# Horizon attention block with feed-forward on 8 cores: the third block's product in another PSUM bank, the last band in four banks, and a new order of issue

**Trace summary.** One profiled execution on the slowest core, in us unless ns is written; L12 is line 12 of the kernel. 1 busy time (PEld: TensorE's weight loads), 2 busy tenths in 40 slices (PEclk: granted clock), 3 DMA queues, 4 the chain that ended last, 5 costly groups with the idle time before them and its releaser, 6 DMA issues.

```text
span 200.1 us, 3921 instructions; the slowest of 8 cores (197.8 to 200.1 us)
## 1 busy us (share of the span) xinstructions
PE 172.9 (86%) x1450; PEld 103.5 (52%) x1450; DVE 154.4 (77%) x215; ACT 149.1 (74%) x117; POOL 137.9 (69%) x97
## 2 busy tenths in 40 slices
PE   7829999869919919999889999997899999989991
PEld 7505654433411413444247545432683789878990
DVE  3399689899999999999999899889955595045302
ACT  2169999959899999999999999999899145200020
POOL 4779999389999999999999799949961000000101
PEclk9985699997975996999999999999999999999999
DMA  4997039839999181000000740000183003600000
GB/s 114 182 313 236 11 75 186 197 89 189 197 242 302 47 231 51 3 0 5 0 0 3 184 130 29 0 2 5 39 174 132 0 0 89 210 20 29 0 0 26
DMA packets 14787, 18.74 MB, mean 94 GB/s; under 512 B 1424, under 2 KB 11952, under 8 KB 14768
## 3 DMA queue, kind: packets, MB, share of 16 engines
q1 hardware_dynamic: 14336, 17.97, 36.4%
q10 hardware_dynamic: 432, 0.52, 0.9%
HBM read 12.98 MB, written 5.51 MB: 92 GB/s over the span
## 4 chain that ended last, share of the span: by engine, by line
PE 40%; DVE 29%; issue 14%; DMA 8%; SPq 4%; DVEq 1%; ACT 1%; POOL 1%; POOLq 0%; ACTq 0%
DVE ring L629 14%; PE lg_ps L896 14%; PE turn_ps L943 4%; PE sum_ps L1058 4%; DVE now_ps L679 3%; PE sum_ps L960 3%; DMA band<-band_scratch 3%; SPq L410 3%; DMA now<-features 2%; PE sum_ps L842 2%; PE now_ps L862 2%; PE lt_ps L1072 2%; DVE E_ L670 2%; DVE lg_sb L621 2%; PE turn_ps L854 1%
## 5 line engine op out<-in xcount | busy, mean ns | idle before, releaser
L573 POOL TENSOR_TENSOR ring<-past,now 128x896 f32<-128x896 f32 (+7 forms) x64 | 125.4, 1997 | 6.4 <-DMA now<-features 3.7
L442 ACT ACTIVATE ring<-ring,posb 128x2048 f32<-128x2048 f32 (+7 forms) x64 | 117.3, 1894 | 2.4 <-POOL ring L573 2.2
L629 DVE TENSOR_TENSOR ring<-past,now_ps 128x1152 f32<-128x1152 f32 (+7 forms) x64 | 79.8, 1277 | 2.6 <-PE now_ps L862 0.8
L896 PE MATMUL lg_ps<-ring,small 128*32 128x512 f32 (+14 forms) x512 | 67.3, 631 | 2.8 <-ACT ring L442 2.8
L583 POOL TENSOR_TENSOR rstd<-ve,minus_half 128x1 f32<-128x1 f32 x8 | 4.4, 551 | 49.2 <-DVE ve L752 49.2
L896 PEld LDWEIGHTS lg_ps<-ring,small 128*32 128x32 f32 x512 | 12.8, 115 | 25.2 <-issue 17.4
L910 PE MATMUL lt_ps<-ident,lg_sb 128*128 128x128 f32 x64 | 11.0, 297 | 7.2 <-DVE E_ L670 7.1
L910 PEld LDWEIGHTS lt_ps<-ident,lg_sb 128*128 128x128 f32 x64 | 7.3, 150 | 17.4 <-issue 16.8
L1058 PE MATMUL sum_ps<-w,hT 128*128 128x256 f32 x64 | 14.9, 381 | 0.0
L451 ACT ACTIVATE th<-lt_ps,half_bias 128x256 f32<-128x256 f32 x16 | 7.4, 464 | 9.9 <-PE lt_ps L910 9.8
L748 DVE BATCH_NORM_STATS2 stats<-sum_ps 128x6 f32<-128x256 f32 x8 | 3.4, 431 | 12.6 <-PE sum_ps L1058 11.3
(11 more groups left out here) (131 smaller groups left out, 222.5 us busy)
## 6 DMA issues: line engine op xcount, KB each, us to landing
band<-band_scratch SPq DMA_DIRECT2D x8, 512.0 KB, 5.3
past<-features SPq DMA_DIRECT2D x4, 512.0 KB, 10.6
band_scratch<-E_ SPq DMA_DIRECT2D x4, 512.0 KB, 13.0
band_scratch<-E_ SPq DMA_DIRECT2D x14, 128.0 KB, 2.4
w<-w1T SPq DMA_DIRECT2D x1, 1024.0 KB, 7.3
w<-w2T SPq DMA_DIRECT2D x1, 1024.0 KB, 12.1
past<-features SPq DMA_DIRECT2D x4, 256.0 KB, 6.5
now<-features SPq DMA_DIRECT2D x4, 224.0 KB, 10.9
```

The costliest lines, as they stand in the source:

```text
L442: nc.scalar.activation(v, v, ACT.Gelu, bias=posb[:, u:u + 1]).then_inc(gelu_done, 1)
L573: nc.gpsimd.tensor_tensor(to, before, at, ALU.subtract).then_inc(diff_pool, 1)
L629: nc.vector.tensor_tensor(to, before, at, ALU.subtract).then_inc(diff_dve, 1)
L896: ins = nc.tensor.matmul(lg_ps[r % 2][32 * hg:32 * hg + 32, :].rearrange("p (h t) -> p h t", h=HPG)[:, :, lo:P], wlog[:, s, :], ring[:, g ...
```

**Old kernel.**

- time, median of 3 runs (lowest to highest): 202.24 us (202.0 to 202.7)
- the profiled execution: its own time: 201.89 us
- its span, slowest core (all cores): 200.1 us (197.8 to 200.1)
- mean granted TensorE clock, all cores: 0.931 to 0.946
- busy: TensorE products / VectorE / ScalarE / GpSimd: 172.9 / 154.4 / 149.1 / 137.9 us
- instructions: 3921

**Reference program.**

```python
strain = disp_win - disp[:, :, :, None, :]            # (B, 16, 512, 64, 16)
fused = strain @ strain_fused_w.T + strain_fused_b    # 16 -> 32
bond_feats, damage_feats = fused[..., :BD], fused[..., BD:]
bond_logits = (gelu(bond_feats + rel_pos_emb @ pos_proj_w.T) @ bond_out_w.T)[..., 0]
damage = sigmoid((gelu(damage_feats) @ damage_out_w.T)[..., 0] + damage_out_b)
logits = where(cmask, bond_logits - damage * 10.0, -inf)
weights = softmax(logits)                             # over the 64 places
out = einsum('bhtw,bhtwd->bhtd', weights, val_win)    # values of the same window
x = layernorm(x + out.reshape(B, T, C) @ c_proj_w.T)
x = layernorm(x + gelu(x @ ternary(W1).T + b1) @ ternary(W2).T + b2)
```

**Patch.** It has three parts. (1) The third block (b = 2) accumulates its second product in the right half of `lg_ps[0]` instead of `sum_ps` (`feed_bank`), so the last block's attention sum no longer waits for it, and its norm comes behind the last block's first norm (`NORM_ORDER`); `feed_out` is issued in quarters instead of halves. (2) The last block's four band pieces get four banks and four places in the ring, which is idle by then (`band_bank`, `turned`); pieces 0 and 2 are copied by VectorE, 1 and 3 by ScalarE (`late_band`); each half of its band is loaded as four transfers of 32 rows, two from SyncE's queue and two from ScalarE's, each of 96 of the 128 places (`last_rows`, `load_last`). (3) All order tables are new, with `BEAT` 8, `project_now` gets a place of its own (`NOW_AT`), and 11 instead of 20 `keep_warm` calls are left.

```diff
-EXP_AT = (36, 48, 40, 124)
-BAND_AT = ((44, 52, 52, 180), (56, 56, 56, 192), (60, 64, 60, 204), (68, 68, 68, 216))
-COPY_AT = ((48, 56, 92, 188), (56, 60, 92, 220), (60, 64, 96, 236), (68, 68, 112, 244))
-WEIGH_AT = ((52, 64, 60, 208), (64, 68, 64, 212), (68, 72, 84, 248), (72, 72, 88, 252))
-TURN_ATTN_AT = (80, 80, 116, 276)
-PROJECT_AT = (80, 80, 120, 280)
-TOKENS_AT = (88, 92, 208, 304)
-HIDDEN_AT = ((96, 104, 224, 312), (96, 108, 228, 320), (100, 108, 232, 324), (104, 108, 236, 336))
-FEED_AT = ((104, 108, 240, 340), (112, 108, 260, 348))
-BEAT = 4
-FILL_AT = (296, 316, 328, 336, 344, 348, 360, 380, 384, 392, 404, 484, 512, 520, 540, 544, 548, 552, 556, 560)
+EXP_AT = (81, 100, 87, 36)
+BAND_AT = ((115, 119, 103, 45), (124, 123, 110, 48), (130, 130, 118, 55), (157, 138, 132, 58))
+COPY_AT = ((104, 118, 135, 52), (110, 127, 139, 50), (129, 131, 149, 60), (139, 139, 157, 56))
+WEIGH_AT = ((149, 132, 114, 57), (150, 139, 130, 62), (160, 142, 137, 63), (164, 149, 138, 65))
+TURN_ATTN_AT = (169, 154, 144, 67)
+PROJECT_AT = (173, 168, 148, 68)
+TOKENS_AT = (197, 189, 159, 73)
+HIDDEN_AT = ((205, 192, 163, 80), (207, 192, 168, 81), (211, 193, 170, 82), (212, 199, 172, 85))
+FEED_AT = ((216, 207, 181, 83), (225, 208, 194, 86), (225, 218, 198, 90), (229, 219, 199, 92))
+BEAT = 8
+NOW_AT = (75, 225, 346)
+FILL_AT = (517, 524, 527, 530, 531, 536, 537, 538, 539, 540, 544)
+LOAD_AT = (549, 553)
...
+NORM_ORDER = (0, 1, 2, 3, 4, 6, 5, 7)
...
             if b == TB - 1:
-                return now_ps[:, HPG * (n % 2):HPG * (n % 2 + 1), :].rearrange("p h t -> p (h t)")
+                if n >= 2:
+                    return (turn_ps, lg_ps[1])[n - 2][:]
+                return now_ps[:, HPG * n:HPG * (n + 1), :].rearrange("p h t -> p (h t)")
             return turn_ps[:]
+
+        def turned(b, n):
+
+            return ring[:, 0, HPG * n:HPG * (n + 1), :] if b == TB - 1 else pt_sb[:, n % 2, :, :]
...
+        def feed_bank(b):
+
+            return lg_ps[0][:, C:2 * C] if b == TB - 2 else sum_ps[:, 0:C]
...
+        def load_rows(b, part, rows, places):
+
+            return (band[rows, part, places, :].rearrange("p s h -> p (s h)"),
+                    scratch[b % 2, rows, (part * BAND + places.start) * SLOTH:(part * BAND + places.stop) * SLOTH])
+
+        def last_rows(part, q):
+
+            return load_rows(TB - 1, part, slice(q * QUAD, (q + 1) * QUAD), slice(q % 2 * QUAD, q % 2 * QUAD + W + QUAD))
...
-                    sp.dma_start(band[:, part, :, :].rearrange("p s h -> p (s h)"),
-                                 scratch[b % 2, :, part * BAND * SLOTH:(part + 1) * BAND * SLOTH]).then_inc(band_in[part], 16)
+                    if b == TB - 1:
+                        for q in range(P // QUAD // 2):
+                            sp.dma_start(*last_rows(part, q)).then_inc(band_in[part], 16)
+                    else:
+                        sp.dma_start(*load_rows(b, part, slice(0, P), slice(0, BAND))).then_inc(band_in[part], 16)
...
+            def load_last(part):
+
+                act.wait_ge(skew_out[(TB - 1) % 2][part], 32 * (TB // 2))
+                act.wait_ge(pt_full, HG * (TB - 2) + 2 * part + 2)
+                for q in range(P // QUAD // 2, P // QUAD):
+                    act.dma_start(*last_rows(part, q)).then_inc(band_in[part], 16)
+
+            def late_band(n):
+                act.wait_ge(pt_full, HG * (TB - 1) + n + 1)
+                nc.scalar.copy(turned(TB - 1, n).rearrange("p h t -> p (h t)"), band_bank(TB - 1, n)).then_inc(pt_act, 1)
...
                 if b == TB - 1:
-                    pe.wait_ge(diff_dve, ALL)
-                    wait(pe, pt_evac, HG * b + n - 1 if n >= 2 else 0)
+                    if n < 2:
+                        pe.wait_ge(diff_dve, ALL)
+                    elif n == 2:
+                        pe.wait_ge(h_gelu, 2 * b)
+                    else:
+                        pe.wait_ge(lg_evac, ALL // GRP)
...
             def feed_out(b, n):
-                y = sum_ps[:, 0:C]
-                pe.wait_ge(h_gelu, 2 * b + n + 1)
+                y = feed_bank(b)
+                pe.wait_ge(h_gelu, 2 * b + n // 2 + 1)
+                if n == 0 and b == TB - 2:
+                    pe.wait_ge(lg_evac, ALL // GRP - 1)
                 if n == 0 and b < TB - 1:
                     feed_bias(b)
-                for f in range(4 * n, 4 * n + 4):
+                for f in range(2 * n, 2 * n + 2):
                     ins = nc.tensor.matmul(y, hT[:, f, :], w2[:, f, :], start=False, stop=(f == FC - 1))
-                if n:
+                if n == 3:
                     ins.then_inc(f2_full, 1)
...
+                for b in listed(step, NOW_AT):
+                    project_now(b + 1)
                 if step in units:
-                    g = step // BEAT
-                    if g % UNITS == UNITS - LEAD - 1 and g // UNITS + 1 < TB:
-                        project_now(g // UNITS + 1)
-                    unit_logits(g)
+                    unit_logits(step // BEAT)
```

More of the change, by code:

```diff
@@ L82 @@
-FEAT_PARTS = ((1, 2), (2, 4))
[L83 to L88, removed]
+OUT_AT = (6, 9, 17, 7, 6, -1, 8, -4, 1, 19, 1, 4, 5, 49, 45, 22)
+TURN_AT = (27, 17, 23, 17, 4, 39, 45, 40, 29, 30, 33, 25, 30, 38, 32, 14)
+TANH_AT = (43, 40, 60, 43, 45, 62, 65, 50, 46, 59, 66, 60, 65, 69, 50, 23)
+COMBINE_AT = (55, 41, 46, 29, 55, 54, 42, 40, 55, 53, 50, 37, 97, 81, 58, 34)
+MASK_AT = (52, 85, 60, 37)
@@ new lines @@
+MAX_AT = (46, 64, 48, 39)
+EARLY_MAX_AT = (542,)
+EXP_AT = (81, 100, 87, 36)
+BAND_AT = ((115, 119, 103, 45), (124, 123, 110, 48), (130, 130, 118, 55), (157, 138, 132, 58))
+COPY_AT = ((104, 118, 135, 52), (110, 127, 139, 50), (129, 131, 149, 60), (139, 139, 157, 56))
+WEIGH_AT = ((149, 132, 114, 57), (150, 139, 130, 62), (160, 142, 137, 63), (164, 149, 138, 65))
+ATTN_AT = (148, 149, 161, 69)
+TURN_ATTN_AT = (169, 154, 144, 67)
+ATTN_OUT_AT = (160, 159, 166, 72)
+PROJECT_AT = (173, 168, 148, 68)
@@ new lines @@
+STATS_AT = (161, 162, 171, 74)
+RSTD_AT = (171, 166, 136, 54)
+NORM_AT = (170, 162, 174, 75)
+TOKENS_AT = (197, 189, 159, 73)
+TOKENS_OUT_AT = (179, 168, 177, 76)
+HIDDEN_AT = ((205, 192, 163, 80), (207, 192, 168, 81), (211, 193, 170, 82), (212, 199, 172, 85))
+GELU_AT = ((225, 211, 175, 78), (233, 220, 179, 89))
+FEED_AT = ((216, 207, 181, 83), (225, 208, 194, 86), (225, 218, 198, 90), (229, 219, 199, 92))
+FEED_STATS_AT = (235, 259, 205, 88)
+FEED_RSTD_AT = (233, 245, 207, 87)
+RESULT_AT = (248, 262, 212, 91)
@@ new lines @@
+LAST = 93
+BEAT = 8
+NOW_AT = (75, 225, 346)
+FILL_AT = (517, 524, 527, 530, 531, 536, 537, 538, 539, 540, 544)
+LOAD_AT = (549, 553)
+FILL = 2
+LATE_FILL_AT = ()
+EARLY_ATTN_AT = (573,)
+LATE_TURN_AT = (571, 576)
+DISP_AT = (-8, -5, 38)
+DISP_OUT_AT = (-7, 11, 64)
+FEAT_AT = (-6, -3, 26, 69)
+FEAT_OUT_AT = (-4, 16, 54, 81)
+FEAT_PARTS = ((1, 2), (2, 4))
+VALUES_AT = (72, 130, 188, 212)
+VALUES_OUT_AT = (90, 137, 187, 248)
+ABS_AT = (15, 23, 24, 29)
+TOTAL_AT = (18,)
+TOTAL_OUT_AT = (37,)
+TERN_AT = (88, 133, 171, 216)
@@ L102, in chunk_on_act, with nth @@
     return k % 2 == 1
+def nth(k):
+    return NORM_ORDER.index(k) + 1
 def first_token(b, wbase):
@@ L423, in _ @@
                     for part in range(PARTS):
[L424 removed]
+                        sp.wait_ge(band_in[part], loads(b - 2))
                 for part in range(2):
@@ L496, in _ @@
             act.wait_ge(pos_made, 1)
-            for step in range(STEPS):
+            for step in range(-BEAT, STEPS):
                 if step in units:
@@ L505, in _ @@
                     exponentials(b)
+                for n in listed(step, LOAD_AT):
+                    load_last(n)
+                for n in (1, 3):
+                    if TB - 1 in due(step, COPY_AT[n]):
+                        late_band(n)
                 for n in listed(step, LATE_TURN_AT):
@@ L697, in band_turned @@
                 dve.wait_ge(pt_full, HG * b + n + 1)
-                wait(dve, pv_done, HG * b + n - 1)
-                nc.vector.tensor_copy(pt_sb[:, n % 2, :, :].rearrange("p h t -> p (h t)"),
-                                      band_bank(b, n)).then_inc(pt_evac, 1)
+                wait(dve, pv_done, HG * b + n - 1 if b < TB - 1 else 0)
+                nc.vector.tensor_copy(turned(b, n).rearrange("p h t -> p (h t)"), band_bank(b, n)).then_inc(pt_evac, 1)
             def attention_rows(b, bank, heads, done):
@@ L738, in sum_and_stats @@
                 b, second = divmod(k, 2)
-                row = sum_ps[:, 0:C]
+                row = feed_bank(b) if second else sum_ps[:, 0:C]
                 if second:
@@ L748, in sum_and_stats @@
                 nc.vector.bn_stats(stats[:, k, :], row).then_inc(stat_done, 1)
-                dve.wait_ge(stat_done, k + 1)
+                dve.wait_ge(stat_done, nth(k))
                 nc.vector.bn_aggr(mv[:, k, :], stats[:, k, :]).then_inc(aggr_done, 1)
-                dve.wait_ge(aggr_done, k + 1)
+                dve.wait_ge(aggr_done, nth(k))
```

(52 more changed lines are left out.)

38 lines of the change are left out of this document (8 added, 30 removed).

**Forecast.** Four engines sharing one stream of units were taken to bound the kernel until about 150 us, then the last block's dependent chain; 3.5 us (tail) plus 1.2 (order), 4.7 off 202.24, gave 197.5 us, range 193.5 to 201.2.

**Outcome.**

| | before | after |
|---|---|---|
| time, median (lowest to highest) | 202.24 us (202.0 to 202.7) | 195.5 us (195.05 to 196.16) |
| the profiled execution: its own time | 201.89 us | 195.05 us |
| its span, slowest core (all cores) | 200.1 us (197.8 to 200.1) | 193.3 us (191.0 to 193.3) |
| mean granted TensorE clock, all cores | 0.931 to 0.946 | 0.945 to 0.965 |
| busy: TensorE products / VectorE / ScalarE / GpSimd | 172.9 / 154.4 / 149.1 / 137.9 us | 167.9 / 152.8 / 149.7 / 138.0 us |

A forecast was written before the change was run, and what follows sets the result against it.

The forecast's parts named there:

- the tail: Last block's dependent chain: load, band to attention rows, and other quarters replacing warming products; 3.5 us gained in sum.
- the order's term: Block 1's product in quarters and a later projection, against TensorE's 3.45 us piece and 5.7 us of waits: 1.2 us, uncertain.
- The load: Last block's band transfer, 5.78 us: fewer bytes from two queues, less the overhead of eight transfers, gain 1.0 us.
- From the band's arrival to the attention rows: Last block, 7.43 us before: with four banks the turns follow each other, 4.9 us remain, 2.5 less.
- The third block's product: Second half holds TensorE 1.73 us behind the band; one 0.9 us quarter stays there, others replace 2.39 us of warming products.
- The other side: Tail clock falls without cover and warming products, or the new order starves ScalarE: 5 us or more back, 203.5; slower 0.12.

The follow-up runs named there:

- a mixture of the old and the new order: The changed kernel with the order of before only for blocks 1 and 2 and the last block's four rounds and maxima: 203.7 us, ratio to before 1.004.

**Why the prediction was right in its time and wrong in its terms.**

The forecast was 197.5 us (193.5 to 201.2), from 202.24; measured were 195.5, 2.0 below the forecast. It laid 3.5 us on the tail (from the last block's exponentials on) and 1.2 us on the new order. The time came out inside the range because the range was wide enough for the order's term, which was three times too small; the tail's terms came near their sum but did not hold one by one, which is luck.

**Main cause.** The new order of issue is the larger part. Alone, with banks, copies and loads as before, it made the kernel 3.7 us faster (198.93 us, ratio 0.982); taken away from the changed kernel it cost 5.5 us (192.8 to 198.3, median span of the cores with a mean granted clock above 0.9). It works at two places. First, ScalarE, which is nearly full from 12 us to its last GELU, waited less for block 0's turned logits. On core 3 the windows (us, then busy time of PE, PEld, DVE, ACT and POOL) of the kernel before are:

```profile
40.00:64.00 24.00, 16.39 (x106) 6.66 (x108) 23.73 (x26) 21.08 (x15) 23.68 (x15) 0.87 0.91 212
...
105.00:148.00 43.00, 40.46 (x345) 22.42 (x344) 39.91 (x48) 41.74 (x30) 38.65 (x21) 1.00 0.23 55
```

Those of the changed kernel:

```profile
40.00:64.00 24.00, 17.32 (x116) 6.85 (x116) 23.79 (x28) 22.63 (x16) 24.00 (x15) 0.86 0.92 214
...
105.00:148.00 43.00, 41.72 (x343) 22.23 (x341) 39.20 (x50) 42.80 (x32) 37.02 (x20) 1.00 0.27 64
```

ScalarE's idle time (24.00 less busy, 43.00 less busy) fell from 2.92 to 1.37 us and from 1.26 to 0.20; between the windows, from 64 to 105 us, it rose from 0.06 to 0.82. With the old order put back for the start and block 0 only, its idle time in the first window was 4.27 us (19.73 busy), and the last GELU ended 2.5 us later on the median core. Second, from the last GELU to the last reduction of maxima it took 9.95 us before and 8.02 after, and 9.83 with the order of before put back for the last stage only. TensorE had a backlog there: before, block 1's second product stood in one piece of 3.6 us ahead of the logits, now it is split around them (core 3):

```profile
140.54 1.89 PE L1125 MATMUL sum_ps<-w,hT 128*128 128x256 f32 x8
...
145.12 1.99 PE L1125 MATMUL sum_ps<-w,hT 128*128 128x256 f32 x8
```

No run moved this product alone, so its share of the 1.9 us is argued and not shown; about 0.8 us of it are VectorE's, whose early reduction of maxima and norm statistics stood later before.

**The order, 1.2 us forecast, 3.7 alone and 5.0 in the changed kernel up to the last exponentials.** This is the step that missed most. It was sized from waits of TensorE for VectorE, and TensorE is not what sets the pace until 140 us. The waits that counted were ScalarE's for TensorE (2.20 us for one tanh on core 3 before, 1.07 for the longest after), because ScalarE, nearly full to its last GELU, has no room to make them up. The backlog of TensorE behind the last GELU was seen only as one block of 3.45 us and not followed to the maxima.

**The tail, 3.5 us forecast.** By sum it was near: with the new order, old structure and new structure differ by 3.4 us (198.93 to 195.5), 3.1 by the ratios. By terms it was not.

- *The load, 1.0 us forecast.* With the load alone put back, in two transfers, the changed kernel took 196.66 us, 1.2 more (the intervals of the two ratios overlap), but the median core lost only 0.4. The transfer itself took 3.74 us on the chain instead of 5.78. Those 5.78 us, from which the term was read, were those of the slowest core, which waited 0.91 us for the band; six of the other cores took 8.32 or 8.33 us from the first exponential to the first turn, as TensorE was still in the third block's product, and one 8.61. So the term was about right in size for the whole kernel, but for a reason that the forecast did not have: as far as the traces tell, the load counts only where the product no longer stands ahead of the band.
- *From the band's arrival to the attention rows, 2.5 us forecast.* The section from the first turn of the band to the first norm's statistics fell by 0.60 us, a quarter of the forecast; to the turn of the attention rows it took 7.43 us on the slowest core before and 6.73 after, where 4.9 was forecast. The sum had counted one weighing of 0.6 us and one quarter of the product; but TensorE does all four weighings (2.08 us), the bias and residual of the product (0.54) and two quarters (0.86 and 1.06) one behind the other, and with four turns (2.34) that makes 6.9 us, without a gap. More banks remove waits, not TensorE's work, and there TensorE was the limit.
- *The third block's product.* What it gives was put at the wrong place. The half that stood on the path behind the band's arrival (1.73 us) was replaced by bias, residual and two quarters (2.46 us). The gain is ahead of it: with the new order and the old structure, 9.82 us pass from the first exponential to the first turn, since the other half and its biases stand there; in the changed kernel 8.06. Without the own bank, all four quarters between the second and third band piece, the kernel took 199.9 us, 4.4 more (3.4 by the median span of the cores with a clock above 0.9): two quarters (1.73), a wait of 1.06 us that a quarter had covered, and on six of the eight cores a lower clock. So order and own bank need each other: order alone gives back 1.49 us at this place.
- *Behind the norm, nothing forecast, 0.58 us measured.* Before, the warming products still ran when the normalised rows were ready: turned at 187.53 us, 0.43 behind the normalisation's end at 187.10. Now it is 0.06 (180.84 to 180.90), and the warming products ahead of the hidden layer (0.61 us) are gone. No run changed these alone; with the new order and the old structure the stage kept its length (15.08 us against 15.11).

**The other side: the clock.** The warning that fewer warming products and an uncovered wait for the band could lower the clock did not come true in the changed kernel: its waits for the band were 0.89 us at most, and the granted clock stayed at 1.00 (2.4 GHz) from 166 to 182 us on core 3. It came true in variants, at about 1.5 us a core and not the 5 us and more of the warning. With the old order in the new structure, core 2 waited 2.50 us and the clock behind it was 0.55 to 0.60; with 1.5 us of warming products in that wait it was 1.00 again, and the kernel gained about 1.0 us more against before. With the last stage's order old, core 5 waited 2.07 us, and four turns that took 0.68 us at full clock took 1.06 behind it, where the granted clock was 0.50 (1.2 GHz). In the Trainium skill, page "TensorE: Matmul & The Clock Gate", the section "HAM oscillation — how this bites in real kernels" describes such a picture: a wait for a DMA between tiles returns the array to half clock, and the next tile starts at it. The traces here agree in kind; the waits in that page's example are about 3 to 5 us long, and here 1.95 to 2.62 us were enough on four cores and not on two.

Nor did the somewhat higher mean clock (0.945 to 0.965 after, 0.931 to 0.946 before) make the early gain. With the order of the start and block 0 put back, three cores that had a mean clock of 0.88 from 12 to 64 us still waited 2.0 to 2.7 us in all for turned logits; in the changed kernel, at 0.84 to 0.87, no core waited more than 1.1.

**What to carry to other kernels.**

Size a new order by the waits of the engine that is full, on every core and not only on the slowest, and follow each of them to the end of its lead: with block 0's order put back, ScalarE's early waits made its last GELU 2.5 us later and the kernel 1.8 us slower. Where an engine is busy without gap, add up all its pieces, since banks and a second copying engine save only waits. Test order and structure each alone and together: the old structure gave back 1.5 us of the order's gain, and a mixture of the old and the new order was slower than either of them in the same structure (199.6 us median span against 198.3 and 192.8).

**What the runs showed of the hardware.**

The granted clock in the tail fell behind some short waits and not behind others. In the traces with the new structure and the third block's own bank (cores with a mean clock above 0.9), the section from the band's first turn to the first norm's statistics took 8.4 to 8.9 us wherever TensorE waited for the last band 1.8 us or less; of six cores that waited 1.95 to 2.62 us, four took 10.1 us for it (1.95, 2.07, 2.50, 2.62) and two stayed at 8.55 (2.15, 2.56). Yet without the own bank all eight cores waited only 1.06 us for the attention rows, behind turns and weighings; on six of them the clock behind the wait was 0.50 to 0.56 (180 to 182 us), which made the projection take 1.85 to 2.02 us, and on cores 4 and 5 it stayed at 1.00 and the projection took 1.13. Eight transfers from two queues instead of two from one brought the first turn of the band only 0.4 us sooner on the median core, though they moved three quarters of the bytes, and ScalarE spent 2.1 us issuing its four (core 3). No run separates the fewer bytes from the second queue.
